# Splitting the projection operands of a two-layer cross-attention into two f16 parts instead of two rounded four-byte floats

### What does this kernel compute?

```python
def layer0(x, xf, Wq, Wk, Wv, gamma_x, beta_x, gamma_f, beta_f):
    xn = layernorm(x, gamma_x, beta_x)
    fn = layernorm(xf, gamma_f, beta_f)
    q, k, v = heads(xn @ Wq), heads(fn @ Wk), heads(fn @ Wv)
    w = softmax(einsum('bthd,bnhd->btnh', q, k) / sqrt(32), axis=2)
    return x + einsum('btnh,bnhd->bthd', w, v).reshape(x.shape)

def layer1(query, key_value, W_qkv, b_qkv, W_o, b_o, ln_gamma, ln_beta):
    Q, K, V = heads(query @ Wq.T + bq), heads(key_value @ Wk.T + bk), heads(key_value @ Wv.T + bv)
    attn = softmax(Q @ K.T / sqrt(32))
    x = (attn @ V) @ W_o.T + b_o + query
    return layernorm(x) * ln_gamma + ln_beta
```

### What does the change do?

The projection weights and the turned activations are stored as two f16 parts instead of two `float32r` parts. The weights are multiplied by 8 (`UPW`) as they are split, so the results in PSUM are 8 times as large; the factor is taken out where keys and values leave PSUM, in the scale of the exponential (which also takes over the 1/sqrt(32) that the keys had), and in the sum behind the output projection. The query biases are multiplied by 8. Matmuls, their number, shapes and order, the plan and the waits of the steady rounds stay.

```diff
+    UPW = 8.0
-        w_q0 = [sb(f"w_q0_{i}", [P, KC, D], F32R) for i in range(2)]
+        w_q0 = [sb(f"w_q0_{i}", [P, KC, D], F16) for i in range(2)]
...
-        xT = [sb(f"xT{i}", [P, KC, ROWS], F32R) for i in range(2)]
-        cT = [sb(f"cT{i}", [P, KC, ROWS], F32R) for i in range(2)]
+        xT = [sb(f"xT{i}", [P, KC, ROWS], F16) for i in range(2)]
+        cT = [sb(f"cT{i}", [P, KC, ROWS], F16) for i in range(2)]
...
-        bias_col = {"qa": BQ0, "qb": BQ}
+        bias_col = {"qa": BQ0, "qb": BQS}
...
-                    act.activation(high[:], raw[:], ACT.Copy).then_inc(s_whigh, 1)
+                    act.activation(high[:], raw[:], ACT.Copy, scale=UPW).then_inc(s_whigh, 1)
...
-                act.activation(p, p, ACT.Exp).then_inc(s_exp, 1)
+                act.activation(p, p, ACT.Exp, scale=SCALE / UPW).then_inc(s_exp, 1)
...
-                    dve.tensor_tensor(low[:], raw[:], high[:].bitcast(F32), ALU.subtract).then_inc(s_wlow, 1)
+                    dve.scalar_tensor_tensor(low[:], raw[:], UPW, high[:], ALU.mult, ALU.subtract).then_inc(s_wlow, 1)
...
-                dve.tensor_scalar(kf[g % 2], key_bank(g)[:, 0:BC], SCALE, cols[:, BKS if LAYERS[q] else ZERO, g:g + 1],
+                dve.tensor_scalar(kf[g % 2], key_bank(g)[:, 0:BC], 1.0 / UPW, cols[:, BK if LAYERS[q] else ZERO, g:g + 1],
                                   ALU.mult, ALU.add).then_inc(s_kfull, 1)
...
-                    dve.tensor_copy(vf[b % 2][0:C, :], value_bank(b)[0:C, :]).then_inc(s_vfull, 1)
+                    dve.tensor_scalar(vf[b % 2][0:C, :], value_bank(b)[0:C, :], 1.0 / UPW, None,
+                                      ALU.mult).then_inc(s_vfull, 1)
...
-                    dve.tensor_tensor(zc[:, t, :], bank_of(kind, t, b), x1b[:, t, :], ALU.add).then_inc(s_low, 1)
+                    dve.scalar_tensor_tensor(zc[:, t, :], bank_of(kind, t, b), 1.0 / UPW, x1b[:, t, :], ALU.mult,
+                                             ALU.add).then_inc(s_low, 1)
...
-                    dve.tensor_tensor(dst, src, high.bitcast(F32), ALU.subtract).then_inc(s_low, 1)
+                    dve.tensor_tensor(dst, src, high, ALU.subtract).then_inc(s_low, 1)
```

More of the change, by code:

```diff
@@ L24 @@
 F32 = mybir.dt.float32
-F32R = mybir.dt.float32r
 F16 = mybir.dt.float16
@@ L214, in build @@
         ones = sb("ones", [P, P])
-        w_q0 = [sb(f"w_q0_{i}", [P, KC, D], F32R) for i in range(2)]
-        w_q1 = [sb(f"w_q1_{i}", [P, KC, D], F32R) for i in range(2)]
-        w_o = [sb(f"w_o_{i}", [P, KC, D], F32R) for i in range(2)]
+        w_q0 = [sb(f"w_q0_{i}", [P, KC, D], F16) for i in range(2)]
+        w_q1 = [sb(f"w_q1_{i}", [P, KC, D], F16) for i in range(2)]
+        w_o = [sb(f"w_o_{i}", [P, KC, D], F16) for i in range(2)]
         k_all = [sb(f"k_all{l}", [P, B, 2, H // GH, C], F16) for l in range(2)]
@@ L224, in build @@
         cols = sb("cols", [P, 10, KC])
-        GX, BX, GF, BF, BQ, BK, BQ0, BKS, ZERO = range(9)
+        GX, BX, GF, BF, BQ, BK, BQ0, GXS, ZERO, BQS = range(10)
         rows_bc = sb("rows_bc", [P, 3, D])
@@ L336, in build @@
         jobs = [(w1v[1], None, wk), (w1v[2], None, wv), (wview(wk0), None, wk), (wview(wv0), None, wv),
-                (wview(wq0), GX, w_q0), (w1v[0], None, w_q1), (wview(woT), None, w_o)]
+                (wview(wq0), GXS, w_q0), (w1v[0], None, w_q1), (wview(woT), None, w_o)]
         LAYERS = (1, 0)
@@ L801, in weights_high @@
                 if scale is None:
-                    act.activation(high[:], raw[:], ACT.Copy).then_inc(s_whigh, 1)
+                    act.activation(high[:], raw[:], ACT.Copy, scale=UPW).then_inc(s_whigh, 1)
                     return
-                act.wait_ge(s_cols, 16 * 6)
+                act.wait_ge(s_bks, 3)
                 for k in range(KC):
@@ L966, in split_context @@
                 dve.wait_ge(s_fsplit, 2 * q + 1)
-                dve.tensor_tensor(low, fnT, high.bitcast(F32), ALU.subtract).then_inc(s_fsplit, 1)
+                dve.tensor_tensor(low, fnT, high, ALU.subtract).then_inc(s_fsplit, 1)
             def weights_low(n):
@@ L977, in weights_low @@
                     ins = dve.scalar_tensor_tensor(low[:, k, :], raw[:, k, :], cols[:, scale, k:k + 1],
-                                                   high[:, k, :].bitcast(F32), ALU.mult, ALU.subtract)
+                                                   high[:, k, :], ALU.mult, ALU.subtract)
                 ins.then_inc(s_wlow, 1)
@@ L1004, in value_full @@
                     dve.wait_ge(s_rows, 16)
-                    dve.tensor_tensor(vf[b % 2][0:C, :], value_bank(b)[0:C, :], bv_bc[0:C, :],
-                                      ALU.add).then_inc(s_vfull, 1)
-                else:
-                    dve.tensor_copy(vf[b % 2][0:C, :], value_bank(b)[0:C, :]).then_inc(s_vfull, 1)
+                    dve.scalar_tensor_tensor(vf[b % 2][0:C, :], value_bank(b)[0:C, :], 1.0 / UPW, bv_bc[0:C, :],
+                                             ALU.mult, ALU.add).then_inc(s_vfull, 1)
+                else:
+                    dve.tensor_scalar(vf[b % 2][0:C, :], value_bank(b)[0:C, :], 1.0 / UPW, None,
+                                      ALU.mult).then_inc(s_vfull, 1)
             def value_low(q, b):
@@ L1049, in _ @@
             dve.wait_ge(s_cols, 16 * 6)
-            dve.tensor_scalar(cols[:, BKS, :], cols[:, BK, :], SCALE, None, ALU.mult).then_inc(s_bks, 1)
+            dve.tensor_scalar(cols[:, GXS, :], cols[:, GX, :], UPW, None, ALU.mult).then_inc(s_bks, 1)
+            dve.tensor_scalar(cols[:, BQS, :], cols[:, BQ, :], UPW, None, ALU.mult).then_inc(s_bks, 1)
             dve.memset(cols[:, ZERO, :], 0.0).then_inc(s_bks, 1)
-            dve.wait_ge(s_bks, 2)
+            dve.wait_ge(s_bks, 3)
             dve.wait_ge(s_fsplit, 2)
@@ L1200, in round_ @@
                             dve.wait_ge(s_bias0, KC)
-                            dve.tensor_copy(cols[:, BQ0, :], key_bank(1)[:, 0:KC]).then_inc(s_bq0, 1)
+                            dve.tensor_scalar(cols[:, BQ0, :], key_bank(1)[:, 0:KC], UPW, None, ALU.mult).then_inc(s_bq0, 1)
                             dve.wait_ge(s_bq0, 1)
```

### What does the profiler show before the change?

How to read it: one execution, slowest core, us unless ns; L and a number is a source line. 1 busy time by engine, 2 the same in 40 slices (tenths; PEclk the granted TensorE clock), 3 DMA queues, 4 the chain that set the end, 5 groups by cost and what they waited for, 6 DMA issues and landing times.

```text
span 1289.3 us, 29725 instructions
## 1 busy us (share of the span) xinstructions
PE 1191.2 (92%) x9968; PEld 983.4 (76%) x9968; DVE 1083.5 (84%) x2371; ACT 788.4 (61%) x1407; POOL 481.4 (37%) x783
## 2 busy tenths in 40 slices
PE   5877899999999999999999999999999999999796
PEld 4656688787787878788787888788787878788674
DVE  5757888888888888888888888888888888888875
ACT  3345665757566666667566666766666666665542
POOL 5202313525262433526252433525252342515242
PEclk9979999999999999999999999999999999999998
DMA  6343010202011020202011020202011020100001
GB/s 211 70 92 125 22 53 18 83 9 81 16 50 39 24 73 16 81 8 73 24 41 49 24 73 8 89 8 73 16 41 56 16 81 9 59 9 26 9 17 42
DMA packets 53620, 61.88 MB, mean 48 GB/s; under 512 B 24085, under 2 KB 24597, under 8 KB 53577
## 3 DMA queue, kind: packets, MB, share of 16 engines
q1 hardware_dynamic: 53577, 61.31, 15.0%
HBM read 26.44 MB, written 16.78 MB: 34 GB/s over the span
## 4 chain that ended last, share of the span: by engine, by line
PE 68%; DVE 17%; issue 7%; ACT 3%; SPq 2%; DMA 2%; DVEq 0%; POOL 0%; POOLq 0%; ACTq 0%
PE misc L597 27%; PE misc L705 14%; PE scores L725 10%; PE turned L735 7%; PE heads_out L753 6%; DVE xT L1089 4%; DVE probT L1124 3%; DVE top L1109 3%; PE scores L691 3%; SPq L394 2%; DVE prob L1117 2%; ACT q_all L864 1%; DVE x L1146 1%; DMA xin<-xnew 1%; DVE rden L1132 1%
## 5 line engine op out<-in xcount | busy, mean ns | idle before, releaser
L597 PE MATMUL misc<-xT,w_q 128*128 128x512 f32 x1476 | 388.9, 408 | 11.3 <-DVE xT L1089 9.9
L597 PEld LDWEIGHTS misc<-xT,w_q 128*128 128x128 f32 x1476 | 268.7, 189 | 72.7 <-DVE xT L1089 14.7
L725 PE MATMUL scores<-k_now,q_all 128*128 128x308 f16 x1536 | 246.2, 297 | 23.5 <-DVE xT L1089 17.3
L907 ACT ACTIVATE probT<-turned 128x384 f16<-128x384 f32 (+1 forms) x512 | 194.3, 434 | 119.0 <-PE turned L735 118.6
L1124 DVE TENSOR_TENSOR probT<-turned,probT 128x384 f16<-128x384 f32 (+1 forms) x512 | 235.9, 461 | 4.1 <-ACT probT L907 4.0
L902 ACT ACTIVATE prob<-prob 128x616 f32<-128x616 f32 x256 | 184.9, 722 | 51.5 <-DVE prob L1117 51.0
L1117 DVE TENSOR_TENSOR prob<-scores,top 128x616 f32<-128x616 f32 x256 | 203.4, 795 | 12.4
L735 PE MATMUL turned<-ident,prob 128*128 128x128 f32 x1280 | 185.1, 276 | 25.0 <-DVE probT L1124 21.2
L705 PE MATMUL misc<-w_o,cT 128*128 128x512 f32 x756 | 201.8, 410 | 0.1
L1109 DVE TENSOR_REDUCE top<-scores 128x8 f32<-128x616 f32 x256 | 199.8, 781 | 1.2 <-PE scores L725 1.1
L735 PEld LDWEIGHTS turned<-ident,prob 128*128 128x128 f32 x1280 | 151.8, 141 | 60.3 <-DVE probT L1124 17.1
(11 more groups left out here) (117 smaller groups left out, 1402.8 us busy)
## 6 DMA issues: line engine op xcount, KB each, us to landing
xnew<-x SPq DMA_DIRECT2D x64, 256.0 KB, 2.7
xin<-xnew SPq DMA_DIRECT2D x64, 256.0 KB, 2.7
result<-zc SPq DMA_DIRECT2D x64, 256.0 KB, 2.0
x1b<-w_turned SPq DMA_DIRECT2D x2, 1024.0 KB, 8.6
x<-w_turned SPq DMA_DIRECT2D x1, 1024.0 KB, 6.7
x<-wk SPq DMA_DIRECT2D x1, 1024.0 KB, 8.2
x1b<-wv SPq DMA_DIRECT2D x1, 1024.0 KB, 5.3
x<-wq SPq DMA_DIRECT2D x1, 1024.0 KB, 5.4
```

The lines of the kernel that those rows point to most:

```text
L597: mm = pe.matmul(dst, w[a][:, k, g * P:(g + 1) * P], act[b][:, k, :], start=(n == 0), stop=(n == 3 * KC - 1))
L725: mm = pe.matmul(scores[:, half, g, 0:GK], q[i][:, 2 * half + g, t * P:(t + 1) * P], k_now[layer][:, j, 2 * half + g, :], start=(r == 0), ...
L907: act.activation(probT[HI][u % 2][:, a:z], turned[:, part, 0:z - a], ACT.Copy).then_inc(s_phigh, 1)
```

### How long did it take before?

| what | value |
|---|---|
| time, median of 3 (lowest, highest) | 1290.2 us (1289.42, 1291.03) |
| span of the profiled execution | 1289.3 us |
| TensorE matmul busy | 1191.2 us, 92% |
| TensorE weight load busy (under the matmuls) | 983.4 us, 76% |
| VectorE busy | 1083.5 us, 84% |
| ScalarE busy | 788.4 us, 61% |
| GpSimd busy | 481.4 us, 37% |
| chain that ended last | PE 68%, DVE 17%, issue 7%, ACT 3% |
| L597 and L705, projections, 512 columns | 1476 and 756 matmuls, 408 and 410 ns mean, 388.9 and 201.8 us |
| L725, scores, f16, 308 columns | 1536 matmuls, 297 ns mean, 246.2 us |
| granted TensorE clock, 64 to 1200 us | 0.99 of full |

### What happened to the run time?

Change in run time: -3.2%.

| kernel | median of its runs (lowest, highest) | ratio to before, 95% interval |
|---|---|---|
| before | 1289.9 us (1289.4, 1291.0) | |
| changed | 1249.9 us (1247.7, 1251.4) | 0.9683 (0.9667, 0.9699) |

What follows compares the result with a forecast made beforehand. TensorE was taken to bound the kernel where projections run. Of 44 to 60 us saved there 85% was counted, 37 to 51, plus 3 from the preamble, about 47 us: 1243 us, range 1225 to 1264.

Steps and rivals of the forecast that it cites:

- TensorE bounds the kernel where the projections are: Longest stretch with projections: TensorE busy for all of 34.11 us, VectorE for 28.35; VectorE busy throughout only in the 8.36 us turning.
- 19 to 26 ns saved on each matmul: Projection matmuls of 512 columns: 235 to 242 ns down to 216, saving 44 to 60 us over 16 blocks.
- VectorE's backlog takes 15% back: Stretch with projections: VectorE's backlog behind the turning stretches eats some saving; 85% counted, so 37 to 51 us.
- Weight loads get shorter but lie under the matmuls: Weight loads of the projections on TensorE: shorter, but hidden under the matmuls; no saving was counted.
- The three-operand sum costs 0.07 us on VectorE: Sum behind the output projection: 751 instead of 682 ns on 64 instructions, 4.4 us of VectorE time, inside its slack.
- The preamble adds about 3 us: Preamble: its 192 projection matmuls were to save about 3 us more.
- 512-column f16 matmuls cost what the rounded ones do, 1293 us: Rival for the projections: no matmul saving, and longer VectorE sums delay its chain, 1293 us; slower was given chance 0.03.

### Why was the prediction right, and where its terms were off?

The forecast was 1243 us, range 1225 to 1264; measured were 1249.9 us, 40.0 below the 1289.9 of before. The mechanism was right. The forecast saving of 47 us came so near to 40 in part by luck: a saving per matmul counted too high was made up for by a discount for VectorE that did not occur.

**Main cause: f16 columns stream faster through TensorE than rounded four-byte ones.** With f16 a matmul of 512 columns starts 216 ns after the last, with rounded floats 233 to 235 ns after it. From one steady projection of twelve matmuls to the next it is 0.21 us less (4.48 against 4.69 us). A round of twelve projections went from 73.08 to 70.50 us, and fourteen such rounds make 36.2 of the 40 us; the first and last rounds and the preamble make the rest. Storing the operands as f16 and changing nothing else gave 1250.7 us; keeping the factor 8 and the new instruction forms but going back to rounded floats gave 1290.6.

**"TensorE bounds the kernel where the projections are": right.** TensorE fills the stretch with seven projections before (34.11 us) and after (32.64). The turning stretch, in which VectorE is busy throughout, stayed at 8.36 us.

**"19 to 26 ns saved on each matmul": the term that was mis-sized.** The f16 side, 0.42 ns a column from the 308-column scores, was exact: 216 forecast, 216 measured. The other side was not. The 242 ns came from one group of twelve, whose first matmul starts early, under the end of the scores, and is recorded with 494 ns where its fellows have 397. The 235 from 24 in a row holds a little of the same: without the first distance the mean is 233. So the saving was 17 ns, (233 - 216) times 12 is 0.20 us, and 0.21 was measured from projection to projection. The term then reads 39 to 41 us on 192 projections instead of 44 to 60.

**"VectorE's backlog takes 15% back": did not happen, and it hid the error above.** In the steady rounds all of the saving showed: 12 times 0.215 is the 2.58 us by which a round became shorter. With one more matmul of twelve left out the round fell by a further 2.59 us, all that TensorE was given, and the time by 41.8 us. In the stretch with seven projections VectorE needs 28.3 us and has 32.6, and TensorE does not wait for it there. VectorE binds only later: with four matmuls of twelve left out TensorE was given 166 us (192 times 0.864), of which half, 83.0, came through; VectorE was busy for 63.1 of 65.7 us of a round, and projections waited for it.

**"Weight loads get shorter but lie under the matmuls": right.** Loads went from 188 to 98 ns. With every projection split into two halves, rounded floats, the matmuls were 121 to 124 ns apart while each load took 189 ns, and the kernel took 11.5 us more for 2,304 more matmuls, 5.0 ns each. Splitting them with f16 cost 4.6 us, 2.0 ns each. So about 3 of the 17 to 19 ns belong to the matmul as such, and the rest to its columns.

**"The three-operand sum costs 0.07 us on VectorE": wrong, without effect.** It takes 683 ns, as the two-operand form does. The price was taken from a three-operand instruction of 751 ns, which also reads a per-partition column and an f16 operand. A row with the same operation name is not a row with the same operands. Which of the two makes the 751 was not tried by itself; the other instruction with such a column (L977, all operands in SBUF) takes 740 ns before and 739 after, with a four-byte third operand and with an f16 one, which points to the column.

**"The preamble adds about 3 us": too high, and it did not last.** The preamble ended 2.1 us earlier, and the lead grew to 4.0 us when the first projection of a block ran at a granted clock of 1.00 instead of 0.52. By the fifth projection only 0.55 us of the lead was left, because TensorE then waited 6.4 us instead of 3.2 in a chain that hung on the transfer of the prepared values. What set the time of that transfer was not followed up.

**"512-column f16 matmuls cost what the rounded ones do, 1293 us": did not happen,** as the 216 ns against 233 to 235 show.

### What carries over to other kernels?

Price a change of operand type by the distances between single starts of matmuls, without the first of a group, which can overlap other work, and scale them by columns. Then read stretch by stretch which engine fills the time. Here the engine that got faster filled its stretch, the next one had 13% of slack in it, and the saving arrived in full, and again in full when as much was taken off once more. Once the other engine was busy for 96% of a round, with four matmuls of twelve left out, only half arrived.

### What did the runs show of the hardware?

At TensorE's low clock the two types stream equally fast. Key projections of 308 columns in the preamble follow a wait of TensorE (4.20 us before, 4.33 after) and run in part at a granted clock of 0.50 (1.2 GHz), then at 1.00 (2.4 GHz). The profile lists them so (count, duration, first and last start). Before, at 0.50 and at 1.00:

```profile
L597 PE MATMUL scores<-w_q,cT x10: 459/460/461, 39.8 to 42.1; 128*128 128x308 f32 x10
```

```profile
L597 PE MATMUL scores<-w_q,cT x31: 301/303/303, 43.4 to 47.6; 128*128 128x308 f32 x31
```

After, at 0.50 and at 1.00:

```profile
L597 PE MATMUL scores<-w_q,cT x11: 462/466/466, 38.5 to 41.1; 128*128 128x308 f16 x11
```

```profile
L597 PE MATMUL scores<-w_q,cT x29: 294/294/294, 42.3 to 46.0; 128*128 128x308 f16 x29
```

With the starts to two decimals, the low clock gives both types the same distance, (42.12 - 39.81) / 9 = 257 and (41.09 - 38.52) / 10 = 257 ns. At the full clock rounded floats come every 140 ns and f16 every 131. So the rounded floats meet a limit of about 0.45 ns a column (140 / 308, and 233 / 512 = 0.455) that the f16 columns at 0.42 do not, and at the low clock neither does. What sets that limit stays open: no run separates the moving operand from the stationary one.

The rounded floats also come unevenly. In the row of 24 with 512 columns their starts are 227 to 238 ns apart behind the first, those of f16 215 or 216 throughout.

The three-operand form of a VectorE instruction with a constant cost nothing over the two-operand form: 683 ns for 512 elements with one operand from PSUM and one float32 from SBUF, in both.
